# The last group's output projection in three banks, with some VectorE work in another order

## What was changed

In the last group, the output projection goes into three banks (one per tile), and VectorE joins and measures tile by tile. The three instructions that quantise the weight, and the maximum over group 5, are placed ahead of the join of group 6. The first gate of the last group comes ahead of the statistics of group 6. One of the three normalised tiles of group 6 is made by GpSimd instead of ScalarE. The scale 448 * 2^20 of the rounding constants is applied in ScalarE's magnitudes, so that one VectorE instruction behind the spread is left out.

```diff
+        def out_bank(j):
+            return (so_ps, h_ps[0], h_ps[1])[j]
...
             def transpose_output(g):
...
                     wait(pe, yn_ready, g.n + 1)
+                    if g.n == G - 2:
+                        pe.wait_ge(yn_part_ready, 1)
...
+            def output_by_tile(g):
+                prods = prod[g.par], wo
+                def part(j, c):
+                    return mm(out_bank(j)[:, 0:D], prods[0][:, c, TILE[j]:TILE[j] + 128], prods[1][:, c, :],
+                              start=False, stop=(c == 1))
+                pe.wait_ge(h2_ready, g.n)
+                pe.wait_ge(kern_ready, G)
+                pe.wait_ge(res_ready, G)
+                for j in range(NT):
+                    mm(out_bank(j)[:, 0:D], ones2[:, :], row2[:, R_OB:R_OB + D], start=True, stop=False)
+                pe.wait_ge(prod_ready, 2 * g.n + 1)
+                part(0, 0)
+                part(1, 0)
+                pe.wait_ge(prod_ready, 2 * g.n + 2)
+                part(0, 1).then_inc(o_tile_ready, 1)
+                part(1, 1).then_inc(o_tile_ready, 1)
+                part(2, 0)
+                part(2, 1).then_inc(o_tile_ready, 1)
...
+                if g.last():
+                    output_by_tile(g)
+                elif g.there():
                     to = so_ps[:, 0:NT * D].rearrange("p (j d) -> p j d", j=NT)
...
                 if (k + -1).last():
+                    pe.wait_ge(h2_ready, G)
                     residual(3)
                     residual(4)
...
-            pe.wait_ge(shift_ready, 1)
+            pe.wait_ge(scales_ready, 1)
             residual(6)
...
-                    run(yabs[:, bass.ts(g.n, T)], yT[:, bass.ts(g.n, T)], ACT.Abs).then_inc(yabs_ready, 1)
+                    run(yabs[:, bass.ts(g.n, T)], yT[:, bass.ts(g.n, T)], ACT.Abs, scale=FP8_MAX * SHIFT).then_inc(yabs_ready, 1)
...
                     wait(act, offset2_ready, g.n + 1)
-                    for j in range(NT):
+                    for j in range(1, NT):
...
+                if k.last():
+                    g = k + -1
+                    pool.wait_ge(offset2_ready, g.n + 1)
+                    nc.gpsimd.tensor_scalar(yn[g.par][:, 0, :], h2[:, g.n * NT * D:(g.n * NT + 1) * D],
+                                            rr2[g.par][:, 0:1], nmr2[g.par][:, 0:1], ALU.mult, ALU.add).then_inc(yn_part_ready, 1)
...
             def largest(g):
                 if g.there():
                     wait(dve, yn_ready, g.n + 1)
-                    if g.last():
-                        dve.wait_ge(yn_rest_ready, 1)
+                    if g.n == G - 2:
+                        dve.wait_ge(yn_part_ready, 1)
...
+            def join_tile(j):
+                dve.wait_ge(res_ready, G)
+                dve.wait_ge(o_tile_ready, j + 1)
+                tile = h2[:, ((G - 1) * NT + j) * D:((G - 1) * NT + j + 1) * D]
+                v.tensor_tensor(tile, out_bank(j)[:, 0:D], tile, ALU.add).then_inc(tile_joined if j < NT - 1 else h2_ready, 1)
+
+            def tile_statistics(j):
+                if j < NT - 1:
+                    dve.wait_ge(tile_joined, j + 1)
+                else:
+                    dve.wait_ge(h2_ready, G)
+                last = v.bn_stats(bn2[:, j, :], h2[:, ((G - 1) * NT + j) * D:((G - 1) * NT + j + 1) * D])
+                if j == NT - 1:
+                    last.then_inc(raw2, 1)
...
                 scale_weight()
+                quantise_weight()
+                largest(k + -2)
                 join(k + -1)
+                gate(k, 0)
                 second_statistics(k + -1)
-                gate(k, 0)
                 gate(k, 1)
                 second_means(k + -1)
                 second_variances(k + -1)
-                quantise_weight()
-                join(k)
+                join_tile(0)
+                join_tile(1)
+                tile_statistics(0)
+                join_tile(2)
+                tile_statistics(1)
                 second_offset(k + -1)
-                second_statistics(k)
+                tile_statistics(2)
                 second_means(k)
                 second_variances(k)
 
-                largest(k + -2)
                 largest(k + -1)
...
-            v.tensor_scalar(xmag[:, 7:8], xmag[:, 6:7], FP8_MAX * SHIFT, None, ALU.mult).then_inc(shift_ready, 1)
             v.tensor_scalar(xmag[:, 2:3], xmag[:, 6:7], FP8_MAX, None, ALU.mult).then_inc(scales_ready, 1)
...
-                v.tensor_scalar(coarse[q][:, :], yabs[:, q * 2 * T:(q + 1) * 2 * T], xmag[:, 7:8],
+                v.tensor_scalar(coarse[q][:, :], yabs[:, q * 2 * T:(q + 1) * 2 * T], xmag[:, 6:7],
                                 ROUNDER * LEAST_EXPONENT, ALU.mult, ALU.max).then_inc(coarse_ready, 1)
...
-            dve.wait_ge(shift_ready, 1)
             coarser(0)
```

More of the change, by code:

```diff
@@ L173, in build @@
             "h2_ready", "raw2", "mean2", "powin2_ready", "offset2_ready", "amax_ready")
-        xmax_part, xmax_all, shift_ready, gain_out, scales_ready = sems(
-            "xmax_part", "xmax_all", "shift_ready", "gain_out", "scales_ready")
+        o_tile_ready, tile_joined, yn_part_ready = sems("o_tile_ready", "tile_joined", "yn_part_ready")
+        xmax_part, xmax_all, gain_out, scales_ready = sems(
+            "xmax_part", "xmax_all", "gain_out", "scales_ready")
         yabs_ready, coarse_ready, sum_done, yq_ready = sems("yabs_ready", "coarse_ready", "sum_done", "yq_ready")
```

## The program it belongs to

```python
h = patches(x) @ W + b                                  # 32 x 91 tokens, D = 128
# attention layer on layernorm(h)
act = silu(xn @ uv_w.T + uv_b)                          # u (256), v (256), base (128)
q, k = rope(base * gamma + beta)
kernel = square(relu((q @ k.T + w_bias[idx]) / sqrt(128)))
out = (u * (kernel @ v)) @ o_w.T + o_b                  # the output projection
h = h + out + layernorm(h)
# quantised layer on y = layernorm(h)
x_scale = 448 / max(abs(y)); w_scale = 448 / max(abs(weight))
res = fp8(y * x_scale) @ fp8(weight * w_scale)
h = h + res / (x_scale * w_scale)
```

## Where the time went without the edit

| | before |
|---|---|
| time, median of 3 runs | 103.49 us (103.48 to 103.56) |
| time of the profiled execution | 103.62 us |
| its span in the profile | 101.7 us |
| TensorE busy | 92.7 us (91%) |
| VectorE busy | 81.7 us (80%) |
| ScalarE busy | 64.2 us (63%) |
| GpSimd busy | 44.8 us (44%) |
| granted TensorE clock | full in all 40 slices |

### Its profile

The page is one execution under the profiler, slowest core; times in us unless marked ns, Lnnn a source line. Parts: engine busy times, 40 slices in busy tenths (PEclk is TensorE's granted clock), DMA queues, the critical chain, the costliest instruction groups (busy, mean ns, idle before and its releaser), DMA issues.

```text
span 101.7 us, 2055 instructions
## 1 busy us (share of the span) xinstructions
PE 92.7 (91%) x674; PEld 82.1 (81%) x674; DVE 81.7 (80%) x298; ACT 64.2 (63%) x149; POOL 44.8 (44%) x58
## 2 busy tenths in 40 slices
PE   5986997999999999999999999999999999947870
PEld 2562696999999999999999999999899965546650
DVE  4579468669789969988996999499994999799950
ACT  3504689694884977597398769968827334535540
POOL 1075537436169439926943992880725033000000
PEclk9999999999999999999999999999999999999999
DMA  2950023050050014005002100300000000003484
GB/s 58 322 154 0 0 54 94 10 148 0 0 126 22 0 47 111 0 0 142 12 3 47 27 0 0 74 6 0 3 0 0 6 0 3 0 0 102 127 229 134
DMA packets 6492, 5.25 MB, mean 52 GB/s; under 512 B 849, under 2 KB 6353, under 8 KB 6482
## 3 DMA queue, kind: packets, MB, share of 16 engines
q1 hardware_dynamic: 6064, 4.93, 18.2%
q10 hardware_dynamic: 418, 0.20, 0.7%
HBM read 2.30 MB, written 1.51 MB: 37 GB/s over the span
## 4 chain that ended last, share of the span: by engine, by line
PE 73%; DVE 14%; issue 3%; ACT 3%; DMA 3%; DVEq 0%
PE bank L446 14%; PE bank L472 11%; PE bank L309 8%; PE bank L311 8%; PE bank L310 7%; PE bank L396 6%; PE bank L341 5%; PE bank L414 4%; DVE summed L1009 4%; DMA wtok<-tok_w 3%; PE bank L431 2%; PE bank L361 2%; PE bank L501 2%; DVE coarse L1003 2%; PE bank L401 1%
## 5 line engine op out<-in xcount | busy, mean ns | idle before, releaser
L446 PE MATMUL bank<-kern,vv 92*128 92x92 f32 x128 | 15.6, 275 | 0.0
L674 POOL TENSOR_TENSOR pcos<-base,con 128x368 f32<-128x368 f32 x8 | 7.8, 975 | 17.5 <-ACT base L532 17.5
L446 PEld LDWEIGHTS bank<-kern,vv 92*128 92x128 f32 x128 | 14.9, 192 | 0.4 <-issue 0.2
L532 ACT ACTIVATE uT<-bank,col 128x368 f32<-128x368 f32 x16 | 8.2, 565 | 8.4 <-PE bank L311 8.4
L692 POOL TENSOR_TENSOR rr<-powin,expo 128x3 f32<-128x3 f32 x8 | 7.2, 902 | 11.4 <-DVE powin L843 11.3
L472 PE MATMUL bank<-wo,prod 128*128 128x128 f32 x96 | 12.0, 275 | 0.0
L472 PEld LDWEIGHTS bank<-wo,prod 128*128 128x128 f32 x96 | 11.8, 191 | 0.0
L588 ACT ACTIVATE xn<-bank,nmrx,rxg 128x128 f32<-128x128 f32 x24 | 9.3, 460 | 3.7 <-DVE nmrx L887 3.7
L699 POOL TENSOR_SCALAR yn<-h,rr,nmr 128x128 f32<-128x128 f32 x18 | 9.3, 528 | 1.1 <-DVE nmr L848 0.6
L798 DVE SCALAR_TENSOR_TENSOR prod<-bank,uT 128x368 f32<-128x368 f32 x16 | 8.4, 532 | 1.7 <-PE bank L446 1.6
L712 POOL TENSOR_TENSOR rr<-powin,expo 128x6 f32<-128x6 f32 x7 | 9.2, 1318 | 1.2 <-DVE powin L911 1.2
(11 more groups left out here) (116 smaller groups left out, 232.7 us busy)
## 6 DMA issues: line engine op xcount, KB each, us to landing
xT<-patches SPq DMA_DIRECT2D x8, 184.0 KB, 2.6
bswp<-base SPq DMA_DIRECT2D x14, 92.0 KB, 2.1
out<-h SPq DMA_DIRECT2D x7, 128.0 KB, 1.9
wuv<-uv_t SPq DMA_DIRECT2D x1, 320.0 KB, 3.1
out<-h SPq DMA_DIRECT2D x1, 224.0 KB, 2.6
out<-h SPq DMA_DIRECT2D x2, 112.0 KB, 2.3
con<-consts SPq DMA_DIRECT2D x1, 156.0 KB, 3.6
wo<-o_t SPq DMA_DIRECT2D x1, 128.0 KB, 3.1
```

The costliest lines, as they stand in the source:

```text
L446: last = mm(per_batch(kv_ps[c], b), vv[g.par][:, b, c * 128:(c + 1) * 128], per_batch(kern[g.par], b), start=True, stop=True)
L532: run(to, src, ACT.Silu, **kw).then_inc(silu_done, 1)
```

## Forecast, written ahead of the run

The prediction took the engine-to-engine path around the last group's output projection as the bound. The spread 0.13 us earlier and 0.12 us saved behind it make 0.25 us together: 103.23 us, range 102.95 to 103.60.

## Timing with the edit

The edit saved 0.7% of the run time.

The changed kernel takes 102.88 us (median of 6 runs, 102.74 to 103.00); the kernel before, in the same comparison, 103.55 us. The ratio is 0.993 with a 95% interval of 0.9914 to 0.9946: faster by 0.7%.

A forecast was written before the change was run, and what follows sets the result against it.

The forecast's parts named there:

- The term behind the spread: After TensorE's spread of the global maximum: one small VectorE instruction and the wait on it go, 0.12 us saved.
- The term ahead of the spread: Last group's output projection up to the spread: joins by tile bring the spread about 0.13 us earlier, not 0.20.
- VectorE's pieces: Last group's joins (0.8 us), statistics (0.68) and small offset, from about 81.85: end near 83.43 instead of 83.63, 0.20 us earlier.
- The power and the offset: Between the last group's statistics and the spread: steps that follow the statistics, with no gain of their own counted.
- TensorE's queue of residual matmuls: After the second gate: residual matmuls start near 82.35 instead of 82.09, with 0.32 us idle ahead of the spread to absorb it.
- The way to the other side: Quantisation slows GpSimd; join of group 6 and both gates slip 0.4 us more, giving 103.75 us; slower by over 0.2%: 0.12.

The follow-up runs named there:

- second comparison: The changed kernel, unaltered, timed and traced once more beside the kernel before: 103.11 us, ratio 0.9950 (0.9936 to 0.9963).

## Review

### Why the forecast had the right sign and too small a size

The forecast was 103.23 us (102.95 to 103.60), 0.25 us less than before; measured were 102.88 us, 0.67 us less, and in a second comparison 0.5% less. The traces are compared over one stretch, from the attention scores of the last group to VectorE's first rounding constants: 12.65 us before and 12.12 us after, 0.53 us less.

**The main cause.** VectorE used to wait until TensorE had finished all three tiles of the last output projection, then joined them in one instruction and took the statistics. With one bank per tile it joins the first tile 0.51 us sooner while TensorE multiplies the rest, and the statistics end 0.35 us sooner, 7.99 instead of 8.34 us from the scores. Put back into one bank with everything else left changed, they ended at 8.34 us again and the stretch grew from 12.12 to 12.48 us, so 0.36 of the 0.53 us hang on the joins by tile. They hang as well on VectorE being free then: with the weight's quantisation (0.87 us) put back in front of the joins, the stretch was 12.49 us. The kernel before had hidden this quantisation in the wait for TensorE; the change could use that wait for joins only because the quantisation found another one: ahead of the join of group 6 VectorE had stood idle for 1.42 us. One part of the change, the first gate ahead of the statistics of group 6, was not tried by itself.

**What keeps the gain.** Behind the statistics GpSimd raises to a power, and VectorE works out the last offset from it and normalises. In between VectorE takes the maximum of group 6, which needs the normalised tiles of that group. With all three made by ScalarE again, the last offset waited for that maximum and the stretch was 12.38 us: without GpSimd's tile, 0.26 us are given back. Such losses cannot be added up, since each of the three parts is needed for much the same 0.3 to 0.4 us. The maximum over group 5, moved as well, was worth only 0.05 us.

**The term behind the spread, 0.12 us: right.** Behind the spread (TensorE's copy of the global maximum to all partitions) one small instruction was left out. The trace shows 0.12 us from the reciprocal on (0.27 instead of 0.39 us), and 0.13 us with that part alone in the kernel before. The timed ratio of that run (0.9973 to 1.003) is too wide to confirm it.

**The term ahead of the spread, 0.13 us: the step that failed.** The forecast let the last statistics end 0.20 us sooner, had TensorE's residual matmuls take 0.07 us of that back, and so had the spread come 0.13 us sooner. It came 0.41 us sooner. Three sizes were off, each to the same side:
- VectorE's pieces, 0.15 us. The first join was forecast at 81.85 us, 6.56 us from the scores, and began at 6.56 us. That is partly luck: the second gate ahead of it ended 0.13 us later than before and not 0.29 us later, but VectorE then waited 0.24 us for TensorE. The three joins, three statistics and one offset that follow were added up end to end, 1.58 us. They took 1.43 us (81.64 to 83.07), because VectorE's rows overlap: the first statistics start at 82.07 us and the row of the two joins ahead ends at 82.15. So the statistics ended 0.35 us sooner and not 0.20.
- The power and the offset, 0.07 us, were taken to follow as before. In the kernel before VectorE had two maxima to take there (1.00 us) and got to the last offset 0.10 us after the power's end (85.11 to 85.21); after, with one maximum less, 0.03 us after it (84.55 to 84.58). With the maximum over group 5 put back there it was 0.10 us again (84.82 to 84.92).
- TensorE's queue of residual matmuls was to take 0.07 us of the gain back. It took none. (The two figures given for it, a start 0.26 us later and 0.32 us of idle time, do not by themselves yield 0.07.) The residuals started 0.15 us later from the scores on (6.95 instead of 6.80), and there were still 0.23 us of idle time ahead of the spread, ended by VectorE's maximum. The row of six instructions, 2.10 us, was also counted as 2.10 us of the engine, but the next transposes started 1.94 us after its start (82.03 to 83.97). The Trainium skill, "TensorE: Matmul & The Clock Gate" (section "Step-by-step: what each phase is for"), says that the drain of one matmul overlaps the fill of the next. This trace agrees: the row of the six ends 0.16 us after the next row has begun.

**The rest, 0.14 of the timed 0.67 us, lies outside the stretch.** Most of it lies outside the profiled span, which runs from the first to the last instruction. Device time less span is 1.80 and 1.79 us for the changed kernel (medians of 6 and 5 executions) and 1.89 and 1.90 us for the kernel before (34 and 15 executions); the spans are recorded to 0.1 us, and the difference shows in every comparison that has them. It hangs on the normalised tile that GpSimd makes: with all three tiles by ScalarE again the median is 1.90 us, and in the other variants of the changed kernel, which keep GpSimd's tile, it is 1.79 to 1.82 us. Why is open. What is left is put down to the start of the kernel, which varies to either side: two executions of the changed kernel, of 102.75 and 103.26 us, differ by 0.50 us at the last group's scores already and by 0.01 us in the stretch. That the late start is why the second comparison gained only 0.5% is inferred from one trace. By the stretch alone, 0.53 us, the gain is still twice the forecast.

**The way to the other side did not come.** The forecast feared that the quantisation would slow GpSimd's tiles of group 5 and delay both gates by 0.4 us. GpSimd's three tiles took 1.40 instead of 1.37 us; the join of group 6 came 0.15 us later from the scores on (3.62 instead of 3.47 us), and the wait for TensorE absorbed all of it: VectorE still waited 0.16 us ahead of the first gate, which began 4.33 us from the scores, and it began at 4.33 us as well with the maximum over group 5 moved back, when the join came at 3.47 us.

### What to carry to other kernels

A join by tile pays where the engine that joins has nothing else to do while the producer works; ask first what fills that wait now, and find that work another wait. After such a gain, look for what ends last behind it: here a normalised tile on another engine was worth 0.26 of 0.53 us. When two profiles are compared, line them up at a row ahead of the change: here 0.21 us of their difference had arisen before the change acted. And compare device time less span too: here 0.1 us of the gain stood in no row.

### What the runs showed of the hardware

The start of the kernel varies by half a microsecond from execution to execution: the scores of the last group began between 75.08 and 75.66 us in the eight traces. TensorE's rate at the start differs with it. These six matmuls stand in the first and in the second trace of the changed kernel:

```profile
6.85 1.47 PE L328 MATMUL bank<-zeros 128*128 128x512 bf16 x6
```

```profile
7.69 2.78 PE L328 MATMUL bank<-zeros 128*128 128x512 bf16 x6
```

They take nearly twice as long in the second, as at the lower of the clock's two levels (1.2 and 2.4 GHz). The trace's record of the granted clock begins, at full, at 4.46 us in the first and at 10.53 us in the second (7.70 us in the kernel before). The views print a full clock where there is no record, so "full in all 40 slices" says nothing of the time ahead of it. Of the eight traces, the one with the earliest record (4.46 us) has the earliest scores, and the two with the latest (10.47 and 10.53 us) have the latest (75.66 and 75.58 us). That the clock sets the start is argued from this; no run tested it.

The two VectorE instructions of the quantisation that read two tiles from SBUF took 0.43 and 0.42 us beside GpSimd's tiles of group 5, and 0.29 us each at their old place, where GpSimd's power ran at the same time; the first of the three, with one tile as its input, took 0.23 and 0.22 us. The Trainium skill, "SBUF — State Buffer" (section "Who interferes with whom"), says that a VectorE instruction with two SBUF inputs contends with a GpSimd instruction that reads SBUF. The trace agrees beside the tiles: the two instructions with two SBUF inputs are slowed, the one with a single input is not. Beside the power it shows no slowing: with the quantisation put back in front of the joins, an instruction with two SBUF inputs ran from 81.68 to 81.97 us, with the power shown from 81.60 to 82.46 us.
